# Decoder, two layers: order of the opening on VectorE, the first weight remainders, and added turns of the identity on TensorE

### What is the reference?

```python
def _layernorm(x, axis=-1, eps=1e-05):
    m = jnp.mean(x, axis=axis, keepdims=True)
    v = jnp.var(x, axis=axis, keepdims=True)
    return (x - m) / jnp.sqrt(v + eps)

# _L0_attn_ref, hs = _layernorm(x), nh, d = 16, 128
q = (hs @ q_w.T + q_b).reshape(B, L, nh, d)
k = (hs @ k_w.T + k_b).reshape(B, L, nh, d)
v = (hs @ v_w.T + v_b).reshape(B, L, nh, d)
beta = jax.nn.softplus(hs @ b_w.T + b_b)
...
gate = jax.nn.silu(hs @ og_w.T)
out = out * gate
return out @ o_w.T + o_b
```

### What does the change do?

On VectorE batch 0 goes through its layer norm ahead of batch 1's statistics, the remainder of head 0's weights is computed there and no longer on GpSimd, and batch 3's statistics move behind the first take_tile. ScalarE copies batch 0's columns ahead of batch 1's rounding. TensorE turns the identity 14 times before batch 0's rows and 10 times after them, into bank 7, whose contents are overwritten later; the turn of batch 1 moves behind projection tile 0, that of batch 2 from behind tile 1 to behind tile 2.

```diff
@@ gpsimd @@
             ln_power(0, 0)
             ln_power(0, 1)
-            weights_lo(0, 0, w_first)
             ln_power(0, 2)
             ln_power(0, 3)
@@ vector @@
             input_stats(0)
+            ln_apply(0, 0)
             input_stats(1)
-            ln_apply(0, 0)
+            v.wait_ge(w_hi, 1)
+            nc.vector.tensor_tensor(W_lo[:, 0].rearrange("p k c -> p (k c)"), w_first,
+                                    W_hi[:, 0].bitcast(F32).rearrange("p k c -> p (k c)"), ALU.subtract).then_inc(w_lo, 1)
+            input_lo(0)
             ln_apply(0, 1)
             input_stats(2)
-            input_lo(0)
             input_lo(1)
-            input_stats(3)
             ln_apply(0, 2)
@@ head_rows @@
                 for t in range(NT):
                     take_tile(h, j, t, after, pairs)
+                    if not after and t == 0:
+                        input_stats(3)
                     if not after and t == 1:
                         input_lo(2)
                         ln_apply(0, 3)
@@ scalar @@
             weights_hi(0, 0, False, w_first)
             input_hi(0)
+            input_columns(0)
             input_hi(1)
-            input_columns(0)
             input_columns(1)
             input_hi(2)
@@ tensor @@
+            def turn_identity(count):
+
+                for n in range(count):
+                    nc.tensor.transpose(bank[7][:, n % 4 * P:n % 4 * P + P], ident[:, :], ident[:, :])
+
             pe.wait_ge(ld_c, 16)
+            turn_identity(14)
             ln_turn(0, 0, bank[6])
-            ln_turn(0, 1, bank[7])
+            turn_identity(10)
@@ head @@
                 for t in range(NT):
                     project_tile(h, j, t, after)
-                    if not after and t == 1:
+                    if not after and t == 0:
+                        ln_turn(0, 1, bank[7])
+                    if not after and t == 2:
                         ln_turn(0, 2, bank[6])
                     if not after and t == 4:
                         ln_turn(0, 3, bank[7])
```

### What did one profiled run look like?

One profiled execution on the slowest core, in us unless ns is written; L12 is line 12 of the kernel. 1 busy time (PEld: TensorE's weight loads), 2 busy tenths in 40 slices (PEclk: granted clock), 3 DMA queues, 4 the chain that ended last, 5 costly groups with the idle time before them and its releaser, 6 DMA issues.

```text
span 883.2 us, 18807 instructions
## 1 busy us (share of the span) xinstructions
PE 849.5 (96%) x6660; PEld 711.5 (81%) x6660; DVE 593.6 (67%) x1627; ACT 477.8 (54%) x1568; POOL 357.0 (40%) x304
## 2 busy tenths in 40 slices
PE   4999999999999999999999999999999999999997
PEld 4889999999998788887676666677777768899997
DVE  6577677777774385643656777776667754488887
ACT  3665665666652012434987782666667564533332
POOL 2234343443331010103656595767786664620000
PEclk9999999999999999999999999999999999999999
DMA  5111111110134101610000000000200010000000
GB/s 140 34 34 65 35 35 63 33 65 33 58 121 154 72 1 52 259 36 1 1 2 1 1 2 1 1 1 1 96 1 28 21 49 1 1 2 13 13 12 12
DMA packets 12378, 34.20 MB, mean 39 GB/s; under 512 B 2810, under 2 KB 7866, under 8 KB 11298
## 3 DMA queue, kind: packets, MB, share of 16 engines
q1 hardware_dynamic: 12322, 33.47, 11.1%
HBM read 32.41 MB, written 1.05 MB: 38 GB/s over the span
## 4 chain that ended last, share of the span: by engine, by line
PE 80%; DVE 9%; ACT 4%; POOL 3%; issue 3%; DMA 1%; SPq 0%; DVEq 0%; POOLq 0%
PE bank L1950 15%; PE bank L2379 6%; PE bank L2492 6%; PE bank L2066 6%; PE bank L1962 5%; PE bank L2418 4%; PE bank L2450 3%; PE bank L2442 3%; PE bank L2573 3%; PE bank L2431 3%; PE bank L1973 3%; PE bank L2196 2%; PE bank L2003 2%; PE bank L1988 2%; PE bank L2338 2%
## 5 line engine op out<-in xcount | busy, mean ns | idle before, releaser
L714 POOL TENSOR_TENSOR norm<-norm,half 128x8 f32<-128x8 f32 x32 | 52.5, 1642 | 133.9 <-DVE norm L939 133.9
L1950 PE MATMUL bank<-W_hi,H_hi 128*128 128x384 f32 x256 | 94.6, 369 | 1.6 <-DVE H_lo L923 0.7
L810 POOL TENSOR_TENSOR work<-work,l_rc 128x512 f32<-128x512 f32 x64 | 65.2, 1041 | 61.8 <-DVE l_rc L1303 61.8
L1950 PE MATMUL bank<-W_lo,H_hi 128*128 128x384 f32 x256 | 86.9, 339 | 0.0
L1950 PE MATMUL bank<-W_hi,H_lo 128*128 128x384 f32 x256 | 86.6, 338 | 0.0
L1785 ACT ACTIVATE work<-bank,l_nm 128x256 f32<-128x256 f32 x128 | 58.9, 473 | 41.6 <-DVE l_nm L1297 41.1
L766 POOL TENSOR_TENSOR work<-work,a_rc 128x512 f32<-128x512 f32 x64 | 65.3, 1042 | 39.5 <-DVE a_rc L1233 39.3
L1527 ACT ACTIVATE sq_out<-work 128x128 f32<-128x128 f32 x128 | 38.6, 302 | 55.4 <-DVE work L988 53.2
L1297 DVE TENSOR_REDUCE l_nm<-bank 128x2 f32<-128x512 f32 x64 | 41.2, 686 | 38.3 <-PE bank L2431 38.3
L1229 DVE TENSOR_REDUCE a_nm<-bank 128x2 f32<-128x512 f32 x64 | 43.0, 674 | 33.4 <-PE bank L2325 33.1
L691 POOL TENSOR_TENSOR ln_r<-ln_var,half 128x2 f32<-128x2 f32 x24 | 16.8, 698 | 117.1 <-DVE ln_var L890 116.8
(11 more groups left out here) (277 smaller groups left out, 2554.9 us busy)
## 6 DMA issues: line engine op xcount, KB each, us to landing
HN<-in_w_head SPq DMA_DIRECT2D x14, 512.0 KB, 3.3
work<-in_qkv_b SPq DMA_DIRECT2D x16, 192.0 KB, 3.4
o_w<-in_o_w SPq DMA_DIRECT2D x1, 2048.0 KB, 10.1
big<-in_wq SPq DMA_DIRECT2D x1, 2048.0 KB, 11.7
o_w<-in_wo_T SPq DMA_DIRECT2D x1, 2048.0 KB, 16.9
big<-in_e_gu SPq DMA_DIRECT2D x1, 2048.0 KB, 7.7
work<-in_wkc SPq DMA_DIRECT2D x1, 1536.0 KB, 6.4
big<-in_qr_T SPq DMA_DIRECT2D x1, 1536.0 KB, 6.4
```

Of the source, the lines that this page charges most:

```text
L714: nc.gpsimd.tensor_tensor(norm[:, 1, a, :], norm[:, 0, a, :], half[:, 0:NT], ALU.pow).then_inc(ss_pow, 1)
L810: nc.gpsimd.tensor_tensor(l_p[:, n], l_p[:, n], l_rc[:, n, :].unsqueeze(2).broadcast_to([P, TB, S]), ALU.mult).then_inc(lp_ok, 1)
L1950: ins = mm(PJ[t % 3][:, 0:3 * D0], x_part[:, k, cols], w_part[:, j, k, 0:3 * D0], start=(k == 0 and m == 0), stop=(k == KT - 1 and m == 2))
```

### How fast was the old version?

| what | value |
|---|---|
| median of 3 runs | 884.57 us (883.17 to 885.33) |
| profiled execution, its own time | 884.98 us |
| its span | 883.2 us |
| PE busy | 849.5 us (96%) |
| DVE, ACT, POOL busy | 593.6, 477.8, 357.0 us |
| chain that ended last | PE 80%, DVE 9%, ACT 4%, POOL 3%, issue 3%, DMA 1% |

### What was predicted before the run?

The prediction took TensorE to bound the kernel, busy 849.5 of 883.2 us. Start 3.3 and pace about 2 made gross 5.3 us; less 1.8 for VectorE, net 3.5, so 881.0 us, range 879.0 to 883.8.

### Faster or slower?

New time over old: 0.9971, so close to no change.

| | before | after |
|---|---|---|
| median | 884.56 us (22 runs, 883.17 to 885.33) | 881.70 us (22 runs, 880.76 to 884.07) |
| ratio | | 0.9971, 95% interval 0.9964 to 0.9978 |
| profiled execution, its own time | 884.98 us | 880.94 us |
| its span | 883.2 us | 879.0 us |
| PE busy | 849.5 us | 852.2 us |

The account below looks back on a forecast made before the run.

Parts of the forecast that it names:

- An earlier start by 3.3 us: Opening: batch 0's rows near 7.05 us and W_lo by 10.1 let the first projection start near 10.8, not 14.16.
- the 11.2 us that TensorE waits for rows: First 60 us: TensorE was said to wait mainly once, 11.2 us, for the first normalised rows.
- The pace, worth about 2 us: First projection matmuls: turning the identity from about 3.7 us should bring the fast pace before 10.8, worth about 2 us.
- VectorE as the pacer, taking back 1.8 us: Tiles 3 to 5: VectorE's norm work between tiles waiting for PSUM banks takes back about 1.8 us.
- The other side: TensorE pauses for VectorE, the fast pace drops, added transposes obstruct: 885.5 us; chances given: same 0.31, slower 0.05.

### Why was the prediction mostly right, and where it missed?

**The main cause.** The changed kernel is 2.9 us faster because TensorE does its first real work earlier and at full pace. In the first trace of each kernel the first projection matmul starts at 10.61 us for 14.16, and the gate projection, the first work behind the six projection tiles of head 0, at 21.57 for 25.57. Nothing behind it changed: from that gate projection to the last group of matmuls it is 853.0 us for 853.1. The two causes were taken apart. The new order with the weight remainder on VectorE, without the turns of the identity, took 883.25 us; the turns alone, in the old order, 885.44; both together 881.7 to 881.9; neither 884.6. So the order carries about 1.3 us by itself, with an interval that just includes none (ratio 0.9979 to 1.0001), the turns add 1.35 on top of it, and alone they brought no gain.

**An earlier start by 3.3 us: right.** It was 3.55 us between the first traces of the two kernels and 2.98 between the second ones (13.65 and 10.67). Batch 0's rows were forecast for 7.05 us and came at 7.25, as x landed 0.24 us later; W_lo was forecast to end at 10.1 and ended at 9.87 (1.23 us on VectorE, 2.34 on GpSimd). The 2.21 us operation that stood beside GpSimd's remainder takes 0.16 now. One row was read loosely: the 11.2 us that TensorE waits for rows are the sum of two waits, 9.1 us for batch 0's and 2.1 for batch 1's. The change acts on both, so the argument stands. With the remainder put back on GpSimd, in the new order, the way from W_hi to the first projection took 0.5 us longer in the trace: GpSimd's 2.34 us stand on it, and not 1.23 and 0.61 on VectorE for W_lo and H_lo. A small VectorE operation stood beside it for 1.31 us again, but off that way. The time was 1.0 us longer by the medians, with intervals that overlap.

**The pace, worth about 2 us: the mechanism right, the size too large.** The first projection matmuls were forecast to start at the fast pace, and they do: about 0.17 us from one to the next for 0.32. But the 4.18 us for twelve of them, from which the gain was counted, came from one trace, in which the pace rose near 19.2 us. A second trace of the same kernel has the rise near 16.8. From the first projection to the gate projection the kernel before takes 11.41 us in the first trace and 10.50 in the second; with so many turns added that TensorE is fast from its first projection matmul, it takes 9.95. That makes the pace worth 1.5 and 0.55 us in the old order. In the new order it is 12.27 us without the turns and 10.96 with them, 1.3 us, and 1.35 by the medians.

**VectorE as the pacer, taking back 1.8 us: right in kind, too large.** From 12.4 to 17.8 us the chain runs over ScalarE and VectorE. At full pace from the first projection to the gate projection the new order takes 10.96 us and the old one 9.95, so 1.0 us is taken back. It includes batch 1's turn, which the change moved into this stretch (0.4 us).

**The other side: the mechanism exists, its place was wrong.** Forecast was that TensorE might pause between the tiles, fall back to the slow pace and end near 885.5. The waits for VectorE between the tiles are 0.36 and 0.15 us in the changed kernel, and the pace holds through them. Between its turns and the first projection it rests 0.65 us in the first trace and 1.85 in the second, and the first projection is fast in both. The turns alone, in the old order, leave rests of 1.59 and 1.17 us ahead of the first projection, and the granted clock there is 0.51 from 14.2 to 17.2 us. That kernel took 885.44 us; its likeness to the 885.5 is in part luck, as its traced execution lost 2.0 us elsewhere. When more turns filled those rests it took 883.47 us, and the projection was fast from its first matmul; the 0.8 us under the kernel before beside it are within the noise (interval 0.9984 to 1.0004).

**The net.** Forecast was 881.0 us, with a range of 879.0 to 883.8; measured 881.7. By the traces the sum is 3.55 us of start and 1.5 of pace less 1.0, 4.0 in all, for the first pair, and 2.98 and 0.55 less 1.0, 2.5, for the second; the medians lie between with 2.9. Forecast was 3.3 and 2 less 1.8. The pace and what VectorE takes back were both put too large and partly cancel, so that the net came nearer than its terms: that part is luck.

**What stays open.** Some executions have a stretch of about 3 us at half clock near 522 us, behind a wait of 1.33 us that the others have too, and lose 1.3 to 2.0 us by it; it was traced once in the changed kernel and once in the one with the turns alone. What decides it, and whether the change makes it more frequent, was not settled. It probably accounts for much of the changed kernel's spread of 880.8 to 884.1 us, as its opening is the same to 0.06 us in two traces: the 8 of 22 executions with a mean granted clock of 1.000 took 880.76 to 882.06 us, the other 14 up to 884.07 (a mean below 1 can also come from the last microseconds, as in the first trace, where it cost nothing). The order was tested only as a whole: what the earlier norm of batch 0, the moved statistics and the moved turns are worth each was not separated. The landing of the first weights, 7.5 to 8.7 us in the traces of the new order, now sets the start of the chain; an earlier issue of that load was not tried.

### What carries over to other kernels?

When a kernel is bound by TensorE from its first matmul to its last, the opening is worth as much as any stage: list what stands ahead of the first real matmul on each engine, and put the batch that it needs through alone (here about 1.3 us, with the turns 2.9). Filler work on TensorE has to reach up to the real work: where it left rests of 1.59 and 1.17 us the real work began at half clock and nothing was gained, and where it filled them the real work was fast from its first matmul. A rest of 1.85 us did no harm in one trace, so read the clock and not only the rest. Before a term of some 2 us is taken from a trace, ask whether it is the same in a second execution; the pace rose 2.4 us apart in two traces of one kernel. And check the terms of a forecast one by one, since two of them that are too large can cancel.

### What did the runs show of the hardware?

- The granted clock can fall again after rests of 1.59 and 1.17 us between short pieces of work: 0.51 from 14.2 to 17.2 us. It need not: after a rest of 1.85 us, in the second trace of the changed kernel, the matmuls kept the fast spacing.
- The clock column reads 1.00 in the opening of the kernel before, also where matmuls follow each other at 0.32 us and not at 0.175; there the distance between matmuls is to be read, not the column.
- A stretch of about 3 us at half clock in the middle of the kernel (0.50 from 522 to 525 us) appears in two of eight traces, which are 1.3 and 2.0 us longer behind the gate projection; the wait of 1.3 to 1.5 us ahead of it stands in all eight.
- An operation of VectorE on two elements stood for 2.21 and 1.31 us beside a GpSimd subtraction of 1024 elements, until that ended, while one of 512 elements with an operand in PSUM kept its 0.69 us.
